# POOL waits for the issue of every second indirect transfer; eight forward transforms move beside the first scatter, and the norms of the first attention output move to later rows

### What does this kernel compute?

```python
xn = _layernorm(x)                       # layer 0
x = x + attention(xn) + moe_top1(xn)     # causal, 1 head of 128, rotary; 8 experts, capacity 512, y = xs @ W[e].T + b[e]
xn = _layernorm(x)                       # layer 1
x = x + hyena(xn) + moe_top2(xn)         # below
...
def _L1_attn_ref(x, Wu, bu, Wv, bv, W1, b1, W2, b2, W3, b3, Wo, bo):
    u = x @ Wu + bu
    v = x @ Wv + bv
    h = filter(W1, b1, W2, b2, W3, b3)   # 1024 x 128, from a position table
    y = u * causal_fft_conv(v, h)        # irfft(rfft(v, 2048) * rfft(h, 2048))
    return y @ Wo + bo
...
def _L1_ffn_ref(x, Wg, W1, b1, W2, b2):  # 4096 tokens, top 2 of 8 experts
    ye = relu(xs @ W1[e] + b1[e]) @ W2[e] + b2[e]
    out = zeros.at[tok_idx].add(ye * p_sorted[:, None])
```

### What does the change do?

Every indirect transfer gets a second semaphore (`engine_sem=issued`), and after every second one POOL waits until that count is reached; the waits on attention rows, projections and expert rounds that paced the scatters are taken out. The norms, additions, gates and routing of the first half go to later rows. The first norm of the last batch's tiles 4 to 7 goes between the sixth and seventh transfer of the first scatter (`NORM_IN_SCATTER`). The projections are put in another order, the first eight forward transforms and their products go into the prelude, and everything of the convolution behind them moves up by eight rounds or so. In the loop the second scatter has 8 transfers ahead of it and 2 for each round, where it had 6 and 3. The first inverse matrices are loaded ahead of the expert rows.

```diff
@@ -165,17 +165,16 @@
 FILT_RADIX_AT, FILT_DFT_AT = 3, 6
 
 SPLIT_AT = 9
-GATES_AT = (23, 24, 28)
-NORM_AT = {21: [(0, 0)], 22: [(0, 1), (1, 0)], 23: [(1, 1)], 25: [(2, 0)], 26: [(2, 1)]}
-ROUTING_AT = {25: 12, 26: 10, 27: R1_STEPS}
-COUNTS_AT = 26
-WEIGHTS_AT = {30: 0, 31: 1}
+GATES_AT = (26, 27, 30)
+NORM_AT = {25: [(0, 0), (0, 1)], 26: [(1, 0), (1, 1)], 28: [(2, 0)], 29: [(2, 1)]}
+ROUTING_AT = {28: 12, 29: 10, 30: R1_STEPS}
+COUNTS_AT = 29
 PARTS = (slice(0, 96), slice(32, 64), slice(64, 96), slice(64, 96))
 
 MOE0_FROM = 8
 GROUP = CAP // P
 
-ADD_AT = (20, 21, 24)
+ADD_AT = (23, 24, 26)
 W_RING = 6
 RING_PAIRS = W_RING // 2
 W_COLS = H1 + 2 + 3 * D
@@ -216,28 +215,31 @@
 
 
 PRELUDE = -3
-FORWARD_AT, INVERSE_AT, BACK_AT = (4, 12), (8, 16), (22, 29)
-RADIX_IN_PRELUDE = 3
-RADIX_AT = {0: 6, 1: 5, 2: 4, 3: 4, 4: 1, 5: 1, 6: 1, 7: 1, 8: 5, 9: 5, 10: 4, 11: 4}
-RADIX_AT.update({r: 1 for r in range(12, 16)})
-RADIX_AT.update({r: 5 if r in (16, 17, 18, 22, 23, 24) else 4 for r in range(16, 29)})
-SUM_AT, SUM_PIECES = 29, 4
-SCATTER_IN_PRELUDE, SCATTER_PIECES = 6, 3
-INV_MATS_AFTER, FW_MATS_AFTER = (22, 38), 30
-BACK_A_AFTER = 62
+VU_ORDER = (0, 1, 2, 3, 8, 9, 10, 11, 4, 5, 12, 13, 6, 7, 14, 15)
+FORWARD_AT, INVERSE_AT, BACK_AT = (None, 4), (0, 8), (14, 21)
+RADIX_FIRST = 10
+RADIX_AT = {0: 6, 1: 6, 2: 5, 3: 5, 4: 1, 5: 1, 6: 1, 7: 1}
+RADIX_AT.update({r: 5 if r in (8, 9, 10, 14, 15, 16) else 4 for r in range(8, 21)})
+SUM_AT, SUM_PIECES = 26, 4
+SCATTER_IN_PRELUDE, SCATTER_PIECES = 8, 2
+NORM_IN_SCATTER = 6
+INV_MATS_AFTER, FW_MATS_AFTER = 24, 16
+BACK_A_AFTER = 58
+ISSUES_APART = 2
 
 
 def conv_at(r):
 
     if r == PRELUDE:
-        return ([("vu", u) for u in range(4)] + [("t", 2 * B - 2), ("t", 2 * B - 1), ("vu", 4), ("vu", 5), ("g", B - 1)]
-                + [("vu", u) for u in range(6, 10)] + [("rc", 2)])
-    if PRELUDE < r <= 0:
-        return [("vu", 14 + 2 * r + u) for u in range(2)]
+        vu = [("vu", k) for k in range(len(VU_ORDER))]
+        return (vu[:8] + [("t", 2 * B - 2), ("t", 2 * B - 1)] + vu[8:10] + [("g", B - 1)] + vu[10:14] + [("rc", 2)] + vu[14:]
+                + [("fw", c) for c in range(NC)])
+    if FORWARD_AT[1] <= r < FORWARD_AT[1] + NC // 2:
+        return [("fw", NC + 2 * (r - FORWARD_AT[1]) + u) for u in range(2)]
     for h in range(HALF):
-        for kind, at in (("fw", FORWARD_AT[h]), ("inv", INVERSE_AT[h])):
-            if at <= r < at + NC // 2:
-                return [(kind, NC * h + 2 * (r - at) + u) for u in range(2)]
+        at = INVERSE_AT[h]
+        if at <= r < at + NC // 2:
+            return [("inv", NC * h + 2 * (r - at) + u) for u in range(2)]
         k = r - BACK_AT[h]
         if 0 <= k <= 4:
             return ([("yt", 4 * h + k)] if k < 4 else []) + ([("wo", 4 * h + k - 1)] if k else [])
@@ -516,6 +518,7 @@
         out_a = sem("out_a")
         out_ready = sem("out_ready")
         stored = sem("stored")
+        issued = sem("issued")
 
 
 
@@ -734,20 +737,25 @@
             def load_mats(c, src):
                 sp.dma_start(mats[:, c, :, :], src[:, c * 4 * P:(c + 1) * 4 * P]).then_inc(mats_loaded[c], 16)
 
+            def inverse_mats(h, c):
+                sp.wait_ge(x_full, NC * h + c + 1)
+                load_mats(c, iv_in)
+
+            for c in range(NC // 2):
+                inverse_mats(0, c)
             wait_sent1(0)
             for n in range(TILES1):
                 if n == TILES1H:
                     wait_sent1(1)
                 load_rows(1, slots1, n)
-                for h in range(HALF):
-                    c = n - INV_MATS_AFTER[h]
-                    if 0 <= c < NC:
-                        sp.wait_ge(x_full, NC * h + c + 1)
-                        load_mats(c, iv_in)
-                c = n - FW_MATS_AFTER
-                if 0 <= c < NC:
-                    sp.wait_ge(b_full, c + 1)
-                    load_mats(c, fw_in)
+                if n == RING[1] - 1:
+                    for c in range(NC // 2, NC):
+                        inverse_mats(0, c)
+                if 0 <= n - INV_MATS_AFTER < NC:
+                    inverse_mats(1, n - INV_MATS_AFTER)
+                if 0 <= n - FW_MATS_AFTER < NC:
+                    sp.wait_ge(b_full, n - FW_MATS_AFTER + 1)
+                    load_mats(n - FW_MATS_AFTER, fw_in)
                 b = n - BACK_A_AFTER
                 if 0 <= b < 2:
                     sp.dma_start(moe_back_a[b], moe1[2 * L * b:2 * L * (b + 1), :].rearrange(
@@ -788,21 +796,21 @@
                 pool.wait_ge(veps_done, J * k + a + n)
                 pool.tensor_tensor(rstd[:, g], veps[:, g], col("minus_half")[:, 0:n], ALU.pow).then_inc(rstd_done, n)
 
-            def behind_attention(i):
-                r = i // 4
-                if i % 4 == 0:
-                    pool.wait_ge(s_full, r + 2)
-                if i % 4 == 1:
-                    pool.wait_ge(pt_full, pt_full_at(r, r % J // 4))
-                if i % 4 == 2 and r:
-                    pool.wait_ge(o_full, r)
+            n_issued = [0]
+
+            def after_issue():
+
+                n_issued[0] += 1
+                if n_issued[0] % ISSUES_APART == 0:
+                    pool.wait_ge(issued, n_issued[0])
 
             def dispatch(h, k, i):
 
                 i += HT * h
                 pool.indirect_dma_start(slots1[:, :], bass.IndirectOffsetOnAxis(ap=(slot1, slot2)[k][:, i:i + 1], axis=0),
-                                        row[:, i, :], None, bounds_check=SLOTS1 - 1,
-                                        oob_is_err=False).then_inc(sent1[2 if k else i % HT // 8], 16)
+                                        row[:, i, :], None, bounds_check=SLOTS1 - 1, oob_is_err=False,
+                                        engine_sem=issued).then_inc(sent1[2 if k else i % HT // 8], 16)
+                after_issue()
 
             def second_ids(h, g):
 
@@ -810,12 +818,12 @@
                 pool.wait_ge(sent1[g], 16 * HT // 2 * (h + 1))
                 pool.tensor_copy(ids[:, at], col("token2b").bitcast(I32)[:, at]).then_inc(ids_done, 1)
 
-            def scatter_rows(dst, slots, bound, done, pace, at, tiles=range(NT)):
-                for i in tiles:
-                    pace(at + i)
+            def scatter_rows(dst, slots, bound, done):
+                for i in range(NT):
                     pool.indirect_dma_start(dst[:, :], bass.IndirectOffsetOnAxis(ap=slots[:, i:i + 1], axis=0),
-                                            row[:, i, :], None, bounds_check=bound,
-                                            oob_is_err=False).then_inc(done, 16)
+                                            row[:, i, :], None, bounds_check=bound, oob_is_err=False,
+                                            engine_sem=issued).then_inc(done, 16)
+                    after_issue()
 
             def send_back(l, n, dst, bound):
 
@@ -824,7 +832,9 @@
                 pool.wait_ge(xs_loaded[m], turn(l, n))
                 pool.indirect_dma_start(
                     dst[:, :], bass.IndirectOffsetOnAxis(ap=row_slots[l][m][:, D:ROWW].bitcast(I32), axis=0),
-                    ys[:, n % UNROLL, :], None, bounds_check=bound, oob_is_err=False).then_inc(sent_back[m], 16)
+                    ys[:, n % UNROLL, :], None, bounds_check=bound, oob_is_err=False,
+                    engine_sem=issued).then_inc(sent_back[m], 16)
+                after_issue()
 
             n_pool = [0]
 
@@ -858,7 +868,7 @@
             pool.wait_ge(ids_done, 1)
             pool.wait_ge(slots_filled[0], 16 * TILES0 // 8)
             pool.wait_ge(slot0_ready, 1)
-            scatter_rows(slots0, slot0, SLOTS0 - 1, sent0, behind_attention, 0)
+            scatter_rows(slots0, slot0, SLOTS0 - 1, sent0)
             pool.wait_ge(moe0_filled, 16 * NT // 8)
             for k in range(TILES0):
                 send_back(0, k, moe0, T - 1)
@@ -874,32 +884,20 @@
                 pool.wait_ge(neg_done, g + 1)
                 pool.tensor_scalar(nbias[:, tiles], nbias[:, tiles], -1.0, None, ALU.mult).then_inc(nbias_done, 1)
 
-            def behind_last_rows(i):
-                r = 27 + i // 6
-                if i % 6 == 0:
-                    pool.wait_ge(s_full, min(r + 2, NT))
-                if i % 6 == 2:
-                    pool.wait_ge(pt_full, pt_full_at(r, r % J // 4))
-                if i % 6 == 4:
-                    pool.wait_ge(o_full, r)
-
             pool.wait_ge(ids_done, 2)
             pool.wait_ge(xn_done, NT + NT // 2)
             pool.wait_ge(slots_filled[1], 16 * TILES1 // 8)
             pool.wait_ge(slot1_ready, 2)
+            inverse_std(2 * B - 1, 0, J // 2)
             for i in range(HT):
-                behind_last_rows(i)
+                if i == NORM_IN_SCATTER:
+                    inverse_std(2 * B - 1, J // 2, J // 2)
                 dispatch(0, 0, i)
             for g in range(2):
                 second_ids(0, g)
             pool.wait_ge(ids_done, 4)
             for i in range(HT):
-                if i == HT // 2:
```

(32 more changed lines are left out.)

### What does the profiler show before the change?

How to read it: one execution, slowest core, us unless ns; L and a number is a source line. 1 busy time by engine, 2 the same in 40 slices (tenths; PEclk the granted TensorE clock), 3 DMA queues, 4 the chain that set the end, 5 groups by cost and what they waited for, 6 DMA issues and landing times.

```text
span 507.6 us, 7799 instructions
## 1 busy us (share of the span) xinstructions
PE 370.7 (73%) x2302; PEld 300.9 (59%) x2302; DVE 294.1 (58%) x782; ACT 225.5 (44%) x551; POOL 254.7 (50%) x254
## 2 busy tenths in 40 slices
PE   2495688969999579679219878888888877778630
PEld 0371255847795258468219767777777766667520
DVE  4958469315767944753125768843676467754415
ACT  1472042324343262434103664455345576675824
POOL 2746467435765210166760477677732354463540
PEclk9998599979999886879658999999999999999985
DMA  9999993623312301011112022444762114523117
GB/s 224 402 206 238 169 147 87 251 71 85 102 47 77 90 2 40 2 42 44 47 57 59 17 64 65 107 143 128 224 196 65 29 37 118 157 74 90 47 42 246
DMA packets 64744, 55.05 MB, mean 108 GB/s; under 512 B 6819, under 2 KB 56683, under 8 KB 64446
## 3 DMA queue, kind: packets, MB, share of 16 engines
q1 hardware_dynamic: 57888, 41.71, 34.1%
q0 software_dynamic: 6656, 12.51, 7.7%
q10 hardware_dynamic: 158, 0.33, 0.4%
HBM read 30.44 MB, written 25.27 MB: 110 GB/s over the span
## 4 chain that ended last, share of the span: by engine, by line
PE 51%; ACT 12%; DVE 12%; issue 11%; POOL 8%; DMA 6%; SPq 1%; POOLq 0%; ACTq 0%; DVEq 0%
PE psS L1164 24%; PE psO L1164 15%; PE psT L1164 8%; ACT hT L1126 7%; POOL slots L803 4%; DMA xres<-in_x 2%; DMA work<-moe 2%; POOL moe L825 1%; DVE work L1715 1%; PE psT L1266 1%; ACT row L1032 1%; POOL w L834 1%; DVE work L1707 1%; DVE work L1708 1%; DMA xT<-moe 1%
## 5 line engine op out<-in xcount | busy, mean ns | idle before, releaser
L825 POOL DMA_INDIRECT moe<-ys,xs x61 | 63.5, 1041 | 64.3 <-DVE ys L1878 30.3
L803 POOL DMA_INDIRECT slots<-row,slot x64 | 65.2, 1018 | 53.9 <-DVE slot L1582 34.0
L1164 PE MATMUL psO<-ring,hT 128*128 128x128 f32 x320 | 45.2, 284 | 44.4 <-ACT hT L1126 44.4
L1126 ACT ACTIVATE hT<-psT,ring 128x128 f32<-128x128 f32 x160 | 45.6, 368 | 59.8 <-PE psT L1164 59.8
L1164 PEld LDWEIGHTS psO<-ring,hT 128*128 128x128 f32 x320 | 38.7, 191 | 52.7 <-issue 52.7
L1060 ACT ACTIVATE ring<-w 128x642 f32 x80 | 55.6, 762 | 0.0
L1164 PE MATMUL psS<-work 128*128 128x512 f32 (+3 forms) x96 | 43.9, 574 | 12.9 <-DVE work L1698 7.4
L1878 DVE TENSOR_TENSOR ys<-psO,ring 128x256 f32<-128x256 f32 x40 | 16.9, 423 | 62.8 <-PE psO L1164 62.6
L825 POOL DMA_INDIRECT moe<-ys,w x35 | 38.4, 1098 | 29.3 <-DVE ys L1878 17.4
L1025 ACT ACTIVATE work<-psT 128x512 f32<-128x512 f32 (+3 forms) x32 | 16.5, 516 | 66.0 <-PE psT L1266 66.0
L816 POOL DMA_INDIRECT slots<-row,slot x32 | 31.8, 994 | 22.6 <-issue 9.6
(11 more groups left out here) (271 smaller groups left out, 778.7 us busy)
## 6 DMA issues: line engine op xcount, KB each, us to landing
slots<-xs SPq DMA_DIRECT2D x14, 516.0 KB, 13.5
mats<-in_iv SPq DMA_DIRECT2D x16, 256.0 KB, 3.6
xs<-slots SPq DMA_DIRECT2D x61, 64.5 KB, 2.0
w<-in_w SPq DMA_DIRECT2D x8, 321.0 KB
w<-slots SPq DMA_DIRECT2D x35, 64.5 KB, 1.9
xres<-in_x SPq DMA_DIRECT2D x4, 512.0 KB, 9.2
mats<-in_fw SPq DMA_DIRECT2D x1, 2048.0 KB, 11.1
moe<-xs SPq DMA_DIRECT2D x4, 512.0 KB, 7.9
```

What stands on the lines that cost most here:

```text
L803: pool.indirect_dma_start(slots1[:, :], bass.IndirectOffsetOnAxis(ap=(slot1, slot2)[k][:, i:i + 1], axis=0), row[:, i, :], None, bounds_ch ...
L825: pool.indirect_dma_start(dst[:, :], bass.IndirectOffsetOnAxis(ap=row_slots[l][m][:, D:ROWW].bitcast(I32), axis=0), ys[:, n % UNROLL, :], ...
L1126: last = act.activation(hT[:, k, :], TP[1][:, k * P:(k + 1) * P], ACT.Relu, bias=pair_w[p % RING_PAIRS][:, k // 2, B1_AT + k % 2:B1_AT + k ...
L1164: return pe.matmul(o, lhsT, rhs, start=start, stop=stop)
```

### What were the times without the change?

| what | us |
|---|---|
| median of 3 runs | 508.44 |
| the profiled execution, its own time | 509.37 |
| its span in the trace | 507.6 |
| PE busy in the span | 370.7 |
| DVE / ACT / POOL busy | 294.1 / 225.5 / 254.7 |
| PE busy in 245 to 262 us | 1.15 of 17.00 |
| PE busy in 262 to 282 us | 17.86 of 20.00 |
| PE busy in 302 to 329 us | 22.58 of 27.00 |
| PE busy in 160 to 176 us | 11.42 of 16.00 |

### What was predicted before the run?

The prediction took expert rounds on PE to bound the kernel from about 282 to 490 us. Removing four transform pairs and adding 2 us for waits gave 508.4 - 13.8 + 2 = 496.6 us, predicted as 496, range 487 to 506.

### What happened to the run time?

The edit hardly moved the run time (+0.45%).

The changed kernel takes 511.12 us, the median of 33 runs (508.52 to 512.99), against 508.62 us for the kernel before in 33 runs (506.21 to 510.96). The ratio is 1.0045 (95% interval 1.0033 to 1.0058): slower by 0.45%. The profiled execution took 510.44 us, with a span of 508.6 us.

A forecast was written before the change was run, and what follows sets the result against it.

The forecast's parts named there:

- the price of the waits: In the forecast's total: 2 us taken off the 13.8 us gain for the new waits on issues.
- the forecast's sum: Whole kernel: 508.4 - 13.8 + 2 = 496.6 us, from a loop 13.8 us shorter and 2 us for waits.
- The start of the loop stays where it was: First expert result at about 286 us, where it stood before (286.31), with the first scatter ending near 276 us.
- the transforms are free where they went: Beside the first scatter, PE nearly idle 245 to 262 us: eight forward transforms moved there save 4 x 3.46 = 13.8 us.
- the late rows as free: Ahead of the first scatter: routing ends at row 30, not 27, at about 233 - 7 + 4 = 230 us.
- a close second on VectorE: At the loop's start: VectorE's chain of routing, 22 radix passes and eight products ends near 283 us.
- The stated way to the other side: Slower, chance 0.11: waits cost 0.5 us per second transfer, packed rows get low clock; first scatter ends 292 us, kernel 511.
- Its second half: Packed rows 23 to 30 run at a low granted clock; together with the waits, the loop starts 16 us late.

### Why was the prediction wrong?

**The main cause.** The changed kernel is 0.45% slower because POOL's wait for every second issue costs 17.7 us: with nothing but this wait taken out it took 493.41 us, not 511.12. That is more than the moved transforms and the rest of the change bring, and without it the change makes the kernel 3.0% faster (ratio 0.9696).

**The step that failed is the price of the waits.** The forecast of 496 us (487 to 506) took 2 us off for them, with no row that had such a wait in it. In the changed trace a wait widens the gap between two transfers from 0.30 to 0.78 or 0.89 us, and there is one for every two of 208 transfers, on a POOL that before issued long rows of transfers 1.27 us apart. Three stretches of it lie on the path, one behind the other:

- In layer 0 a scatter's pair takes 3.02 us, not 2.55, and so does a pair of results. Against the run without waits the last result is sent at 163.0 us and not 151.9, PE waits 3.5 us for scattered rows where it had no such wait, VectorE waits 9.7 us for sends and not 3.3, and the scatter of layer 1 starts 10.7 us later (236.6 and 225.9 us). This part was missing from the forecast altogether: it looked for the waits in the 32 transfers of one scatter.
- This scatter takes 54.4 us instead of 49.9, 4.5 us more, and its end is 15.3 us later. Thirteen gaps are widened, by 7.2 us together. Of these 2.0 us are hidden, since without the waits the norm after the sixth transfer comes too early and waits 2.38 us for VectorE, not 0.36, and some 0.7 us since the transfers themselves are a little shorter.
- PE stands idle from about 286 to 295.4 us and comes back at a granted clock of 0.50 (295.4 to 302.5 us), the lower of its two levels: eight expert matmuls take 2.07 us, where they take 1.05 a round later, and the first transforms 4.78 us instead of 3.46. Most of this is no price of the waits, since the run without them has it too, after an idle time of only 2.10 us (2.07 us, and 4.00 for the transforms). From the first expert row on PE to the results of the second round it takes 14.1 us here, 12.7 without the waits, and 10.7 in the two runs where PE went straight on into the loop. So the start of the loop adds about 0.6 us of landing and loading and 1.5 us of lower clock. With the 10.7 and the 4.5 above this makes the 17.3 us by which the last result of the loop is later.

The Trainium skill, page "Perfetto Trace Analysis", section "DMA Instruction — SWDGE (GPSIMD)", says that the recorded end of such a transfer is the end of writing its descriptors and not the end of the data's move. The traces agree: most records take 0.97 us, and in the changed kernel the data land 2.3 us after the issue for results and 2.8 us for scatters (medians). What a wait on the issue adds, 0.48 us and more, stands in no record; only the gap before the next transfer shows it.

**What held.** Without the waits the forecast's sum is 508.4 - 13.8 = 494.6 us, and 493.41 was measured. The start of the loop stays where it was, as forecast (287.0 and 286.3 us), and the transforms are free where they went: PE was busy for all of the 24 us from 238 to 262 us in the changed kernel, where it had been for 6.5. The loop gets shorter: 202.7 us before, 185.7 in the run without waits, 16.9 less. 13.8 of it are 4 x 3.46 us. Another 2.67 us are the last two projections of u, which the kernel before does in its first round and the change does ahead of the loop; the forecast didn't count them. In the chain of the kernel before they are

```profile
286.03 2.67 PE psS L1164 x24
```

That the sum comes so close has luck in it: it took the late rows as free, which cost 9.0 us without the waits, and had no gain at the start of the loop, where PE, with neither late rows nor waits, makes its first results 8.3 us earlier than in the kernel before (276.6 and 284.9 us). The two misses nearly cancel.

**The later rows were judged as free, and they cost.** The forecast let routing end at 230 us and said the rest fits. With the waits in place, additions, norms, gates and routing back at rows 20 to 28 gave 496.13 us, 15.0 less; without the waits the same move gave 484.38 us instead of 493.41, 9.0 less. (The places of two norms go with the rows in these runs.) The rows of the attention run faster ahead of the moved work: in the changed kernel the exponential of row 27 starts at 196.5 us where it was 207.9, a lead of 11.5 us. Then the work is packed into rows 27 to 30 and row 31 starts at 231.8 us, a lead of 0.5. PE's waits for the exponentials of ScalarE, from 95 to 240 us, grow from 4.2 to 13.8 us. So what rows 20 to 26 won is given back before the attention ends, and the routing, which starts the scatter, is 19 us later. In the run without waits the end of attention isn't worse either (row 31 at 221.1 us, and 224.2 with the early rows), but the scatter starts 16.5 us later (225.9 and 209.4).

**The two costs add up, since they meet in one chain.** All four kernels here have the rest of the change. Neither late rows nor waits: 484.38 us. Late rows alone: 493.41 (9.0 more). Waits alone: 496.13 (11.8 more). Both: 511.12 (26.7 more, where the single costs sum to 20.8). On the scatter alone they do add up: it ends at 260.8 us with neither, 275.7 with the late rows, 276.6 with the waits and 291.0 with both, 14.9, 15.8 and 30.2 us later. Alone each is partly hidden from the kernel's time, because the prelude on VectorE and PE (second routing, radix passes, eight transforms) is a second chain: with neither, VectorE's radix steps end at 256.8 us, PE's transforms follow until 272.9 and PE goes straight on into the loop, and a scatter that ends at 260.8 doesn't matter. With the waits alone this second chain, itself 12.2 us later, still sets the start (285.1 us). Together they push the scatter to 291.0 us, well past that chain, and PE waits for it 9.45 us. The forecast had a close second on VectorE at 283 us (the end of its products); the last of them end at 293.7 us in the changed kernel and at 284.2 without the waits, and it is PE's transforms ahead of the expert rows, not the products, that were shown to hold the start of the loop where the scatter doesn't.

**The stated way to the other side came to pass, in size.** It had 0.5 us for every second transfer, the scatter ending at 292 us and a kernel of 511; measured were 291.0 and 511.12. It named the right price of a wait and gave it too small a chance. That its sum meets the time so well has luck in it, since the waits in the first layer, 10.7 us, weren't in it. Its second half, late rows at a low clock, has rows for it: from 200 to 208 us the granted clock was 0.50, with PE busy 7.07 of 8.00 us, where the kernel before had 0.78, and sixteen small matmuls of the gates, in the chain that ended last, took 3.55 us at 200.93 and 1.92 us at 210.55. From 216 to 228 us it was 0.99, where before it was 0.73. How much of the late rows' price is clock no run separates.

**The waits hurt the old schedule more.** Put on the kernel before, they took 28.0 us (536.56). There a round of the loop holds five transfers; with waits they need 8.2 us against PE's 6.80, so POOL sets the pace of these rounds. With four a round, as the change has it, they need two pairs of 3.02 us, about 6.0 us, and the rounds stay at 6.80.

Left open: what longer distances between waits (every fourth or eighth issue) would cost, and what the waits were to protect against. The runs without them show one place where transfers stall by themselves: ahead of the 29th of the first-layer scatter POOL is idle 5.55 us (5.28 with the early rows), and 2.13 us in all three runs with the waits. The scatter still ends earlier without them (99.6 us against 104.2), and what causes the stall is not shown. Elsewhere in the scatters the transfers go 1.27 us apart, like those before.

### What carries over to other kernels?

A wait on the issue of a transfer is paid in the gap before the next one, so count it per transfer over the whole kernel, in each stage where the issuing engine sets the pace, and not over the one scatter that is on the path now. Before work is moved to later rows, ask which of it starts a long serial chain (here routing, then 32 transfers on POOL); the rows that get free ahead of it are worth nothing if the chain's start is pushed back. And where two chains end within a few microseconds of each other, the price of a delay is only seen with the other one in place: measure both alone and together.

### What did the runs show of the hardware?

- The issue wait costs the same 0.48 us (gap 0.77 to 0.78 instead of 0.30) in the scatters and in the transfers of results, 0.59 us (0.89) in a part of the scatter, from 261 to 282 us.
- Transfers get longer on POOL in places: 2.02 us at 250.18 us of the changed kernel while VectorE ran radix steps, 0.97 us at 258.01 when VectorE was idle. The Trainium skill, page "DMA: Bandwidth & Descriptors", section "SWDGE vs HWDGE vs iDMA", says that VectorE can lock GpSimd out of the memory that holds the descriptor rings while it runs in a two-port mode. The two rows point the same way. But VectorE at work isn't enough: beside its products the transfers at 275.86 to 280.26 us took 0.97 us each, and so did the one at 267.69 beside radix steps. No run isolates it.
- PE's granted clock at the start of the loop was 0.50 after 9.45 us of idle time and 0.55 after 2.10 us, and 1.00 in the two runs where PE went on without such a wait.
